# The embedding's bias added by VectorE while it takes the rows out of the accumulator

**Profile.** How to read it: one execution, slowest core, us unless ns; L and a number is a source line. 1 busy time by engine, 2 the same in 40 slices (tenths; PEclk the granted TensorE clock), 3 DMA queues, 4 the chain that set the end, 5 groups by cost and what they waited for, 6 DMA issues and landing times.

```text
span 1661.6 us, 28775 instructions
## 1 busy us (share of the span) xinstructions
PE 1542.8 (93%) x10151; PEld 839.4 (51%) x10213; DVE 1220.6 (73%) x2108; ACT 885.3 (53%) x1871; POOL 732.5 (44%) x1028
## 2 busy tenths in 40 slices
PE   5889999999999999999999899999999999999985
PEld 3345555454554545455454555545555554554553
DVE  5578687686867868687786877768687786868745
ACT  3355554655545555454655545555564555555554
POOL 4417254370734617164360734517264370824423
PEclk9899999999999999999999999999999999999998
DMA  7517254361635616264361734617254370635010
GB/s 267 158 39 165 71 146 129 82 172 36 176 99 123 151 52 174 62 163 117 90 168 43 170 91 121 154 58 176 54 155 126 90 179 31 180 82 128 14 39 26
DMA packets 145228, 189.22 MB, mean 114 GB/s; under 512 B 11904, under 2 KB 104384, under 8 KB 145088
## 3 DMA queue, kind: packets, MB, share of 16 engines
q1 hardware_dynamic: 129672, 137.04, 30.1%
q0 software_dynamic: 15360, 50.34, 13.1%
q10 hardware_dynamic: 56, 0.00, 0.0%
HBM read 123.25 MB, written 64.09 MB: 113 GB/s over the span
## 4 chain that ended last, share of the span: by engine, by line
PE 46%; DVE 23%; ACT 12%; issue 9%; DMA 8%; POOL 1%; SPq 1%; DVEq 0%; POOLq 0%; ACTq 0%
DMA catq<-cat_scr 5%; DVE catB L1158 5%; PE mma L265 4%; PE mma L267 4%; PE mma L266 4%; PE mmc L265 4%; PE mmc L267 4%; PE mmc L266 4%; DVE catT L1163 3%; DMA cat_scr<-cat 2%; PE sco L265 2%; DVE qk L1201 2%; PE sco L267 2%; PE sco L266 2%; PE mmb L265 2%
## 5 line engine op out<-in xcount | busy, mean ns | idle before, releaser
L465 POOL TENSOR_SCALAR_AFFINE_SELECT dec<-dec 128x512 f32<-128x512 f32 x64 | 44.1, 689 | 507.8 <-ACT dec L986 507.8
L1158 DVE STREAM_TRANSPOSE catB<-catq 128x512 f32<-128x512 f32 x180 | 198.5, 1103 | 10.1 <-DMA catq<-cat_scr 10.1
L1163 DVE SCALAR_TENSOR_TENSOR catT<-catB,catT 128x512 f16<-128x512 f32 x180 | 170.3, 946 | 28.9 <-ACT catT L937 28.9
L937 ACT ACTIVATE catT<-catB 128x512 f16<-128x512 f32 x180 | 111.9, 622 | 89.3 <-DVE catB L1158 89.3
L265 PE MATMUL mma<-wt,catT 128*128 128x512 f16 x384 | 147.0, 383 | 2.3 <-DVE catT L1154 2.1
L265 PE MATMUL mmc<-wt,catT 128*128 128x512 f16 x384 | 146.2, 381 | 2.1 <-DVE catT L1154 2.1
L267 PE MATMUL mma<-wt,catT 128*128 128x512 f16 x384 | 147.0, 383 | 0.0
L266 PE MATMUL mma<-wt,catT 128*128 128x512 f16 x384 | 146.8, 382 | 0.0
L267 PE MATMUL mmc<-wt,catT 128*128 128x512 f16 x384 | 146.3, 381 | 0.0
L266 PE MATMUL mmc<-wt,catT 128*128 128x512 f16 x384 | 146.1, 381 | 0.0
L420 POOL DMA_INDIRECT cat<-n_L_tok_ngram_table_dram,idx_now x128 | 123.9, 968 | 35.4 <-issue 33.0
(11 more groups left out here) (346 smaller groups left out, 4693.6 us busy)
## 6 DMA issues: line engine op xcount, KB each, us to landing
cat_scr<-cat SPq DMA_DIRECT2D x60, 768.0 KB, 3.5
catq<-cat_scr SPq DMA_DIRECT2D x240, 192.0 KB, 5.5
cumb<-cum_scr SPq DMA_DIRECT2D x64, 256.0 KB, 3.8
out_dram<-obuf SPq DMA_DIRECT2D x64, 256.0 KB, 2.3
k32T<-in_L_tok_W_dram SPq DMA_DIRECT2D x8, 256.0 KB, 6.6
cat<-n_L_tok_ngram_table_dram,idx_now POOLq DMA_INDIRECT x128, 6.4
vs<-in_L_tok_W_dram SPq DMA_DIRECT2D x4, 256.0 KB, 8.3
cat<-L_tok_unigram_table_dram,idx_now POOLq DMA_INDIRECT x64, 5.4
```

The costliest lines, as they stand in the source:

```text
L465: pool.affine_select(out=dec[:, :, :], in_=dec[:, :, :], compare_op=ALU.is_ge, fill=0.0, base=0, pattern=[[0, H], [1, P]], channel_multipl ...
L937: copy(catT[:, g, 0, :], catB_slot(c, g), ACT.Copy, scale=SW).then_inc(cat_hi[g], 1)
L1158: V.transpose(catB_slot(c, g).rearrange("p (q m i) -> p m q i", q=KD, m=4), catq[:, c % 2, :, g, :].rearrange("p m (j q) -> p m q j", q=KD ...
L1163: V.scalar_tensor_tensor(catT[:, g, 1, :], catB_slot(c, g), SW, catT[:, g, 0, :], ALU.mult, ALU.subtract).then_inc(cat_lo[g], 1)
```

**Old kernel.**

- time, median of 3: 1663.05 us
- the profiled execution: its own time, its span: 1663.47 us, 1661.6 us
- TensorE (PE) busy: 1542.8 us, 93%
- VectorE (DVE) busy: 1220.6 us, 73%
- ScalarE (ACT) busy: 885.3 us, 53%
- GpSimd (POOL) busy: 732.5 us, 44%
- granted TensorE clock, mean: 0.99
- chain that ended last, by engine: PE 46%, DVE 23%, ACT 12%, issue 9%, DMA 8%

**Reference program.**

```python
def _L0_tok_ref(input_ids, unigram_table, ngram_table, W, b, norm_w):
    ...
    concat = jnp.concatenate(feats, axis=-1)            # 3 x 512 wide
    out = concat @ W + b
    var = jnp.mean(out * out, axis=-1, keepdims=True)
    return out * jax.lax.rsqrt(var + EPS) * norm_w
```

**Change tried.** The bias row is kept as float32, on all partitions (`bias_b`, a tile of its own). A new VectorE pass, `tok_bias`, reads a tile's bank once its third block is done, undoes the scale, adds the bias and writes the rows to `hbuf`. ScalarE's mean square and VectorE's norm read `hbuf` in place of the bank. TensorE's reuse of the bank waits for this pass (`tok_sum`) in place of the norm (`h_ok`). The bias matmul and what prepares its operands are gone. In the a phase the new pass stands at the head of the VectorE work of tiles two to four, and for the last tile at the end of the phase.

```diff
         wffn = sb("wffn", [P, KD, D], bf16)
-        bias_hi = sb("bias_hi", [64, D], f16)
-        bias_r = sb("bias_r", [P, D], f16)
-        sw_rows = sb("sw_rows", [P, P], f16)
+        bias_b = sb("bias_b", [P, D])
         normt_b = sb("normt_b", [P, D])
...
         first_copied = sem("first_copied")
-        bias_hi_ok, bias_ok = sem("bias_hi_ok"), sem("bias_ok")
+        tok_sum = sem("tok_sum")
         round_ok, wo_in, wo_hi, wo_lo = map(sem, "round_ok wo_in wo_hi wo_lo".split())
...
                 i = slice(c % 2, c % 2 + 1)
-                up = SW ** 4
-                inv_sqrt(b, c, ms[:, i], ms_ok, rms_u[:, i], rms_u_ok, rms_r[:, i], rms_ok, ALU.mult, up / D, ALU.add, up * RMS_EPS)
+                inv_sqrt(b, c, ms[:, i], ms_ok, rms_u[:, i], rms_u_ok, rms_r[:, i], rms_ok, ALU.mult, 1.0 / D, ALU.add, RMS_EPS)
 
...
                     last = split3(tok_bank(c)[:, :], hi[:, j], lo[:, j], wt[:, 0, k, :], wt[:, 1, k, :],
-                                  k == 0, False)
-                if g == NG - 1:
-                    last = nc.tensor.matmul(tok_bank(c)[:, :], sw_rows[:, :], bias_r[:, :], start=False, stop=True)
+                                  k == 0, k == NG * KD - 1)
                 last.then_inc(tok_mm[g], 1)
...
                     on_transpose(b, p3)
-                    pe.wait_ge(h_ok, tiles(b, c0 + 2))
+                    pe.wait_ge(tok_sum, tiles(b, c0 + 2))
                 v_proj(b, c0 + 1)
...
                     ffn(b, p2, trb)
-                pe.wait_ge(h_ok, tiles(b, c0 + 3))
+                pe.wait_ge(tok_sum, tiles(b, c0 + 3))
                 v_proj(b, c0 + 3)
...
                         if t >= 2:
-                            pe.wait_ge(h_ok, tiles(b, n - 2))
+                            pe.wait_ge(tok_sum, tiles(b, n - 2))
                         tok_matmul(b, n, 0)
...
                     if g == 0 and c >= 2:
-                        pe.wait_ge(h_ok, c - 1)
-                    if c == 0 and g == NG - 1:
-                        pe.wait_ge(bias_ok, 2)
+                        pe.wait_ge(tok_sum, c - 1)
                     tok_matmul(0, c, g)
...
             def mean_square(b, c):
-                act.wait_ge(tok_mm[NG - 1], tiles(b, c))
-                copy(junk[:, :], tok_bank(c)[:, :], ACT.Square, scale=SW ** -2, accum_out=ms[:, c % 2:c % 2 + 1]).then_inc(ms_ok, 1)
+                act.wait_ge(tok_sum, tiles(b, c))
+                copy(junk[:, :], hbuf[:, c % TS, :], ACT.Square, accum_out=ms[:, c % 2:c % 2 + 1]).then_inc(ms_ok, 1)
 
...
             act.wait_ge(small_in, 64)
-            copy(bias_hi[:, :], bias_b[0:64, :], ACT.Copy, scale=SW).then_inc(bias_hi_ok, 1)
             copy(wf[:, :, :, 0], wf32[:, :, :], ACT.Copy, scale=SW).then_inc(wf_hi, 1)
...
 
+            def tok_bias(b, c):
+                dve.wait_ge(tok_mm[NG - 1], tiles(b, c))
+                V.scalar_tensor_tensor(hbuf[:, c % TS, :], tok_bank(c)[:, :], SW ** -2, bias_b[:, :], ALU.mult,
+                                       ALU.add).then_inc(tok_sum, 1)
+
             def tok_norm(b, c):
                 dve.wait_ge(rms_ok, tiles(b, c))
-                V.scalar_tensor_tensor(hbuf[:, c % TS, :], tok_bank(c)[:, :], rms_r[:, c % 2:c % 2 + 1], normt_b[:, :],
+                V.scalar_tensor_tensor(hbuf[:, c % TS, :], hbuf[:, c % TS, :], rms_r[:, c % 2:c % 2 + 1], normt_b[:, :],
                                        ALU.mult, ALU.mult).then_inc(h_ok, 1)
...
                     if nxt and t >= 1:
+                        tok_bias(b, n - 1)
                         cat_split(b, n, 1)
...
                         ffn_residual(b, c - 2, ffn_bank(nxt))
+                    if nxt and t == TM - 1:
+                        tok_bias(b, n)
 
...
             dve.wait_ge(small_in, 64)
-            dve.wait_ge(bias_hi_ok, 1)
-            dve.wait_ge(const_ok, 3)
-            V.tensor_copy(bias_r[0:1, :], bias_hi[0:1, :]).then_inc(bias_ok, 1)
-            V.scalar_tensor_tensor(bias_r[32:33, :], bias_b[32:33, :], SW, bias_hi[32:33, :], ALU.mult, ALU.subtract).then_inc(bias_ok, 1)
             dve.wait_ge(wf_hi, 1)
...
                     first_cat_split(c, g)
+                tok_bias(0, c - 1)
                 tok_norm(0, c - 1)
...
                             apply_absolute_value=True).then_inc(wabs_ok, 1)
+            tok_bias(0, TM - 1)
             tok_norm(0, TM - 1)
...
```

More of the change, by code:

```diff
@@ L136, in lm_tower_kernel @@
         obuf = sb("obuf", [P, 2, D])
-        bias_b = xn2
         wabs = sb("wabs", [P, 1]); alpha = sb("alpha", [P, 1]); ainv = sb("ainv", [P, 1])
@@ L398, in _ @@
             pool.memset(one_c[:, :], 1.0).then_inc(const_set, 1)
-            pool.memset(bias_r[:, :], 0.0).then_inc(const_set, 1)
-            pool.memset(sw_rows[:, :], SW).then_inc(const_set, 1)
             pool.memset(magic_c[:, :], MAGIC).then_inc(const_set, 1)
             pool.memset(nmagic_c[:, :], -MAGIC).then_inc(const_set, 1)
-            pool.wait_ge(const_set, 11)
+            pool.wait_ge(const_set, 9)
             for m, op, mul, step in ((ident, ALU.not_equal, 1, -1), (ident16, ALU.not_equal, 1, -1), (upto, ALU.is_ge, -1, 1)):
```

**After the run.** Change in run time: +1.5%.

The change makes the kernel slower: 1690.16 us (median of 4, 1683.72 to 1690.68) against 1663.26 us, a ratio of 1.0152 with a 95% interval of 1.0127 to 1.0177. The predicted time was 1669 us, the range 1654 to 1682.

A forecast was written before the change was run, and what follows sets the result against it. The prediction took TensorE to bound the kernel (busy 1542.8 of 1661.6 us), with VectorE setting the pace in third tiles. 15 x (0.72 + 0.1 - 0.44) = +5.7 us led to 1669 us, range 1654 to 1682.

The forecast's parts named there:

- All 64 matmuls would be worth 14.1 us; those of the third and fourth tile count, 0.44 us a phase, the prologue brings nothing: TensorE, a phases: 64 x 0.22 = 14.1 us if all count; first two tiles' savings vanish in a 1.22 us wait.
- VectorE sets the pace in the third tile, and the pass costs about 0.72 us there; the norm reading SBUF another 0.1 us: Third tile, 15 phases with a next group: pass right ahead of oT, 0.72 us later each; norm from SBUF 0.1 more.
- The fourth tile has room: Fourth tile of a phase: the oT order shifts without hitting the output projection.
- In the q phases the pass is free: q phases: VectorE waits a lot and TensorE does not wait for it, so the added pass costs nothing.
- The sum, +5.7 us: Whole kernel: 15 x (0.72 + 0.1 - 0.44) = +5.7 us, prologue about zero; slower by over 0.2% given 0.50.

**Why the prediction was wrong.**

Main cause of the measured 1.0152: 64 passes of 0.68 us on VectorE, put where TensorE waits for VectorE's next results. With the same order and waits but the pass cut to 8 of 512 columns (0.155 us each) the kernel took 1663.5 us; with the full pass 1684.9 us, 21.4 us more. In both of these kernels the norm reads the accumulator; with the norm reading the new rows in SBUF, as the change has it, the time is 1690.2 us. Where the pass stands decides much of it: moved behind the work that TensorE waits for, with the mean square taken early from the accumulator (without the bias), a kernel with the same VectorE instructions took 1673.3 us. With the early square kept and the pass back at the head of the tile (for the last tile at the end of the phase) it took 1686.0 us; in the arrangement of 1673.3 us, putting back the change's order for the last tile alone gave 1681.9 us.

Step by step, the tile and phase times being means of single profiled executions:

- **All 64 matmuls would be worth 14.1 us; those of the third and fourth tile count, 0.44 us a phase, the prologue brings nothing.** The total of this step, 6.6 us, was near, its places were not. Without the matmuls and with nothing in their place the kernel took 1658.3 us, 5.2 us less than before. TensorE's busy time fell by 13.7 us, but its waits for oT and xnT grew by 8.4 us. The third tile kept its length (17.52 and 17.53 us), the fourth became 0.11 us shorter, and a phase with its q phase 0.17 us shorter, 2.5 us in all. The other half came outside the phases: kernels without the matmuls in which the clock fell to half as often up to the first phase as in the kernel before reached that phase 1.2 to 2.2 us earlier.
- **VectorE sets the pace in the third tile, and the pass costs about 0.72 us there; the norm reading SBUF another 0.1 us.** The mechanism was right, and so, nearly, was the price of the pass: from 8 columns to the full width the third tile grew by 0.54 us, and in VectorE's stream the pass is 0.60 us. What failed is the 0.1 us. The third tile grew by 1.62 us in all, 24 us over 15 phases, and with the norm reading the accumulator it took 18.28 us in place of 19.14. In one third tile, from one xnT on VectorE to the next, 15.66 us became 17.03: 0.60 us is the pass, and 0.76 us is a split of two SBUF operands that became 1.58 us beside a GpSimd operation (1.06 us with the norm reading the accumulator). TensorE then waits longer for oT and xqT. The estimate of 0.1 us asked how the norm itself would vary; it did not ask which neighbours a shift of all that follows would bring beside GpSimd. About 0.2 of the 1.62 us are two third tiles in which the granted clock fell to half (21.7 us each, where others took 20.0), which the prediction did not reckon with.
- **The fourth tile has room.** It has in every second phase. In the second phase of a batch row it has not: there the pass ahead of oT makes TensorE wait, 0.91 us in this one, on its timeline after the change:

```profile
669.92 0.38 PE L262 MATMUL mmb<-wo,oT 128*128 128x512 f16 x1 [0.91 <-DVE oT L1235]
```

  There the output projection starts 5.15 us into the tile on average, 4.13 before; in the other phases 3.80 and 3.70. The fourth tile grew by 0.34 us over all. The prediction had read one phase and taken it for all.
- **In the q phases the pass is free.** This held in most phases of the change itself and failed in the kernels around it. The pass, ScalarE's square, GpSimd's root and the norm form one chain for the last tile of a phase. On VectorE's timeline after:

```profile
681.00 0.68 DVE L1165 SCALAR_TENSOR_TENSOR hbuf<-mmc,bias_b 128x512 f32<-128x512 f32 x1
683.49 0.75 DVE L1170 SCALAR_TENSOR_TENSOR hbuf<-hbuf,rms_r,normt_b 128x512 f32<-128x512 f32 x1 [1.81 <-POOL rms_r L435]
...
685.79 0.68 DVE L1235 SCALAR_TENSOR_TENSOR oT<-tra,oT 128x512 f16<-128x512 f32 x1
```

  The norm starts 18.58 us after the first scores matmul of the tile (664.91), where before it started 16.74 us after it (657.49 to 674.23), and oT comes behind it. With this order for the last tile alone put into the arrangement of 1673.3 us, each q phase grew by 0.72 us, and the whole by 8.6 us; with the full pass and the norm reading the accumulator it grew by 0.57 us against the pass of 8 columns. In the change itself it is 0.21 us on average: about 1 us in the two q phases behind the tiles at half clock, 0.4 in one more, and about 0.1 or less in the other eleven. What the chain costs there beside the other delays was not run by itself.
- **The sum, +5.7 us.** Measured +26.9 us. In the order in which the parts were added: without the matmuls -5.2, the new order with a narrow pass +5.2, the width of the pass +21.4, the norm from SBUF together with the earlier release of the accumulator bank +5.2 us, together 26.6; the kernel before differed by 0.2 us between the two sets of runs. The last part is within the overlap of two intervals, so its size is open, while the longer GpSimd and VectorE instructions are plain in the traces.

The collision is one that the Trainium skill names: "SBUF — State Buffer", section "Who interferes with whom", says that a VectorE instruction with two SBUF inputs contends with a GpSimd instruction that reads SBUF, and that the order of issue decides which of them waits. The traces agree: the pass, with one input in the accumulator, stayed within 669 to 693 ns; the norm went from 46.4 us (22.9 + 23.5) to 57.9 us in all when both inputs came from SBUF, and GpSimd's pT from 69.6 to 84.3 us. Where a norm started 0.06 us ahead of pT, it took 0.71 us and pT 1.67.

**What to carry to other kernels.**

Trading a matmul for a VectorE pass is judged by what VectorE owes TensorE at that place, not by the share of busy time: 73% busy in the mean was full in the third tile, and leaving out 64 matmuls brought 5.2 us where the width of 64 passes cost 21.4. If such a pass must be added, put it behind the work that the other engine waits for, and let a reduction that needs the same data start from the accumulator: here the two together were worth 16.8 us, and the kernel was still 10 us slower than before. Read the slack in at least two neighbouring phases, and count for an inserted pass also which SBUF operations it moves beside GpSimd.

**What the runs showed of the hardware.**

A VectorE scalar_tensor_tensor of 128x512 with one input in the accumulator took 669 to 693 ns in all 64 passes of the change; in the same kernel the same kind of instruction with both inputs in SBUF (the split catT) took from 0.66 us up to 3.06 us. The longer one was not always VectorE's: GpSimd's 128x512 tensor_tensor went from 1.16 to 1.67 us when it met the norm. In the same profiled execution the granted clock fell to half in two third tiles just after a 1.99 us wait, and each of them took 21.7 us where others took 20.0. I had not expected that a shift of a few tenths of a microsecond turns one such meeting into the next: one split took 0.82, 1.06, 1.58 or 0.66 us in four kernels that do the same work there.
